# Part of the shared expert of layer 2 moved from the scan to the routing, experts' rows stored by tiles, and the layer 3 experts rearranged

## The edit

The layer 2 scan computes six of the shared expert's eight blocks (its stream of items is shorter, and fills the first gaps of every chunk). The other two are computed in the routing in pieces of 512 columns: 16 units, two before the ranking's matmuls and the rest behind them. The shared expert's weights stay in SBUF, and from the routing's end their tiles take the weights of every second routed expert. Each expert's 732 output rows are stored in six parts. In layer 3 the transposes and stores of the rows come partly before the scores, without the staging copies; the loops are unrolled, weights and gathered rows have three buffers, the first weights are loaded in the routing, and the experts overlap on TensorE.

```diff
 
-def layer2_scan(nc, sem, xT, cT, ident, hN, scores, Wx, Wh, bias, h0, Wr, ln_g, ln_b, W1s, W3s, W2s):
+def layer2_scan(nc, sem, xT, cT, ident, hN, scores, Wx, Wh, bias, h0, Wr, ln_g, ln_b,
+                shared_w, FC):
 
     STEPS = 32
...
     CT = COLS // P
     HALF = COLS // 2
-    E, F = Wr.shape[1], W1s.shape[1]
-    FC = F // P
...
+    WIDE = 512
+    WIDES = N // WIDE
+    OWN = FC - first_f
+    UNITS = WIDES * OWN
...
-                for e in range(2):
-                    load_w13(sp, e)
-                    load_w2(sp, e)
+                load_w13(sp, 0)
+                load_w2(sp, 0)
                 sp.wait_ge(zeroed, 16)
+                sp.wait_ge(ab_pre, UNITS)
+                load_w13(sp, 1)
+                sp.wait_ge(o_pre, WIDES)
+                load_w2(sp, 1)
...
+                def up(u):
+                    c, f = u // OWN, first_f + u % OWN
+                    if u >= 2:
+                        pe.wait_ge(hid_ready, u - 1)
+                    for w, dst in ((w1s, a_ps), (w3s, b_ps)):
+                        for k in range(KC):
+                            last = nc.tensor.matmul(dst[u % 2][:], w[:, k, f * P:(f + 1) * P],
+                                                    cT[:, k, c * WIDE:(c + 1) * WIDE], start=(k == 0), stop=(k == KC - 1))
+                    last.then_inc(ab_pre, 1)
+
+                def down(u):
+                    c, f = u // OWN, first_f + u % OWN
+                    if f == first_f and c:
+                        pe.wait_ge(x_ready, c)
+                    pe.wait_ge(hid_ready, u + 1)
+                    for k in range(KC):
+                        last = nc.tensor.matmul(o_ps[k][:], w2s[:, f, k * P:(k + 1) * P], hid[:, u % 2, :],
+                                                start=(f == first_f), stop=(f == FC - 1))
+                    if f == FC - 1:
+                        last.then_inc(o_pre, 1)
...
+                up(0)
+                up(1)
                 pe.wait_ge(masked, 1)
                 nc.tensor.matmul(t_ps[:], same.rearrange("p t b -> p (t b)"), m, start=True, stop=True)
                 nc.tensor.matmul(r_ps[:], lower.rearrange("p t b -> p (t b)"), m, start=True,
                                  stop=True).then_inc(ranked, 1)
                 pe.wait_ge(of_b_ready, 1)
...
+                nc.tensor.matmul(t_ps[:, 0:JE], earlier[:], of_b[:], start=True, stop=True)
+                nc.tensor.matmul(t_ps[:, JE:2 * JE], every[:], of_b[:], start=True, stop=True).then_inc(b_pre, 1)
+                for u in range(2, UNITS):
+                    down(u - 2)
+                    up(u)
+                for u in range(UNITS - 2, UNITS):
+                    down(u)
 
             @block.scalar
...
+                def shared(u):
+                    dve.wait_ge(sig_ready, u + 1)
+                    nc.vector.tensor_tensor(silu[:, u % 2, :], a_ps[u % 2][:], sig[:], ALU.mult).then_inc(silu_ready, 1)
+                    dve.wait_ge(silu_ready, u + 1)
+                    if u >= 2 and (u - 2) % OWN == OWN - 1:
+                        dve.wait_ge(o_pre, (u - 2) // OWN + 1)
+                    nc.vector.tensor_tensor(hid[:, u % 2, :], b_ps[u % 2][:], silu[:, u % 2, :],
+                                            ALU.mult).then_inc(hid_ready, 1)
+
+                def add(c):
+                    dve.wait_ge(o_pre, c + 1)
+                    for k in range(KC):
+                        x = xT[:, k, c * WIDE:(c + 1) * WIDE]
+                        last = nc.vector.tensor_tensor(x, o_ps[k][:], x, ALU.add)
+                    last.then_inc(x_ready, 1)
+
+                for u in range(UNITS):
+                    shared(u)
+                    if u >= OWN and u % OWN == 1:
+                        add(u // OWN - 1)
...
                                                     start=(f == 0), stop=(f == FC - 1))
                         last.then_inc(y_pre, 1)
 
             @block.scalar
             def _(act):
                 act.preload_act_table(ACT.Sigmoid)
-                act.nop().then_inc(y_out, 16)
...
                             nc.scalar.activation(sig[:, h, :], a_ps[h][:], ACT.Sigmoid).then_inc(sig_ready, 1)
 
-                    act.wait_ge(y_out, e * 16 + 16)
+                    if e:
+                        act.wait_ge(y_out, e * (RT * 16))
                     for r in range(RT):
                         act.wait_ge(y_pre, e * RT + (r + 1))
                         nc.scalar.activation(y[:, r, :], y_ps[r % 2][:], ACT.Copy).then_inc(y_done, 1)
-                    act.wait_ge(y_done, e * RT + RT)
-                    act.dma_start(ye[e * CAP:(e + 1) * CAP, :].rearrange("(t p) d -> p t d", p=RP), y[:]
-                                  ).then_inc(y_out, 16)
-                act.wait_ge(y_out, E * 16 + 16)
+                        if r:
...

...
-                    pe.wait_ge(staged, g + 1)
-                    pe.wait_ge(copied, g * 2 + 2)
-                    for t in range(TILES):
-                        for k in range(KC):
-                            last = nc.tensor.transpose(n_ps[t // 2][:, t % 2, k * P:(k + 1) * P],
-                                                       stage[:, k, t * P:(t + 1) * P], ident[:])
-                    last.then_inc(turned, 1)
+                for g in range(EARLY, GROUPS):
+                    turn(g)
                 pe.wait_ge(found, 1)
...
-                act.wait_ge(exp_in, 1)
-                nc.scalar.activation(prob[:], scores[:], ACT.Exp, bias=col[:, 1:2],
-                                     accum_out=col[:, 2:3]).then_inc(expd, 1)
-                act.nop().then_inc(rows_out, 16)
-                act.nop().then_inc(copied, 2)
-                with act.Fori(0, GROUPS) as g:
-                    act.wait_ge(turned, g + 2)
-                    act.wait_ge(rows_out, g * 16 + 16)
+                for g in range(GROUPS):
+                    if g == EARLY:
+                        act.wait_ge(exp_in, 1)
+                        nc.scalar.activation(prob[:], scores[:], ACT.Exp, bias=col[:, 1:2],
+                                             accum_out=col[:, 2:3]).then_inc(expd, 1)
+                    if g >= 2:
+                        act.wait_ge(rows_out[g % 2], g // 2 * 16)
                     for h in range(2):
-                        nc.scalar.activation(rows[:, 2 * h:2 * h + 2, :], n_ps[h][:], ACT.Copy).then_inc(copied, 1)
+                        act.wait_ge(turned, g * 2 + h + 1)
+                        nc.scalar.activation(rows[:, g % 2, 2 * h:2 * h + 2, :], n_ps[h][:],
+                                             ACT.Copy).then_inc(copied, 1)
...
                 nc.vector.tensor_scalar(col[:, 1:2], col[:, 0:1], -1.0, None, ALU.mult).then_inc(exp_in, 1)
-                dve.nop().then_inc(turned, 1)
-                with dve.Fori(0, GROUPS) as g:
-                    dve.wait_ge(turned, g + 1)
...
+                def gather(e):
+                    if e >= 3:
+                        pool.wait_ge(turned, e - 2)
+                    for q in range(PAIRS):
+                        nc.gpsimd.indirect_dma_start(
+                            out=got[:, e % 3, q, :], out_offset=None, in_=c_rows,
+                            in_offset=bass.IndirectOffsetOnAxis(ap=place[:, e, q:q + 1], axis=0),
+                            bounds_check=N - 1, oob_is_err=False).then_inc(s_got[e % 3], 16)
...
+                for e in range(3):
+                    gather(e)
+                for e in range(E):
+                    scatter(e)
+                    if e + 3 < E:
+                        gather(e + 3)
...
+                def turn(e):
+                    pe.wait_ge(s_got[e % 3], e // 3 * MOVED + MOVED)
+                    for q in range(PAIRS):
+                        for k in range(KC):
+                            last = nc.tensor.transpose(t_ps[k][:, q * P:(q + 1) * P],
+                                                       got[:, e % 3, q, k * P:(k + 1) * P], ident[:])
+                    last.then_inc(turned, 1)
+
+                def dense(e, w, src, dst, done):
+                    for m in range(KC):
+                        for k in range(KC):
+                            last = nc.tensor.matmul(dst[m][:], w[:, e % 3, k, m * P:(m + 1) * P], src[:, k, :],
+                                                    start=(k == 0), stop=(k == KC - 1))
+                    last.then_inc(done, 1)
+
+                def finish(e):
+                    pe.wait_ge(h2_ready, e + 1)
+                    for q in range(PAIRS):
+                        n = e * PAIRS + q
+                        if n >= 2:
+                            pe.wait_ge(res_ready, n - 1)
+                        for k in range(KC):
+                            last = nc.tensor.matmul(y_ps[q % 2][:], h2[:, k, q * P:(q + 1) * P], w3[:, e % 3, k, :],
+                                                    start=(k == 0), stop=(k == KC - 1))
+                        last.then_inc(y_pre, 1)
+
+                turn(0)
```

(161 more changed lines are left out.)

121 lines of the change are left out of this document (42 added, 79 removed).

## What the kernel has to compute

```
# layer 2: tanh scan, layer norm, 7 routed experts (top 2, capacity 732) and one shared expert of 1024 inner units
next_h = tanh(prev_h @ Wh + x_t @ Wx + b)
h = layernorm(scan(x)); gates, idx = softmax(top_k(h @ Wr, 2))
routed = combine(silu(xe @ W1[e]) * (xe @ W3[e]) @ W2[e])      # xe: rows sent to expert e
shared = silu(h @ W1s) * (h @ W3s) @ W2s
x = x + routed + shared
# layer 3: LSTM scan, then 16 experts; each takes its 64 best steps of every sequence
vals, idx = top_k(softmax(c @ Wg + bg over the steps), 64)
h = relu(tok @ w1 + b1); h = relu(h @ w2 + b2); out[idx] += (h @ w3 + b3) * vals
x = x + out
```

## Baseline

| | |
|---|---|
| time, median of 3 | 5562.97 us (5561.7 to 5568.07) |
| the profiled execution | 5563.88 us, its span 5562.1 us |
| TensorE busy over the span | 4676.4 us, 84% |
| TensorE busy, 2600 to 2700 (layer 2 scan) | 97.64 us |
| a matmul of 256 columns there (two start 0.86 us after two others) | 0.43 us |
| granted clock, 2400 to 2420 (scan, first chunks) | 0.50 |
| granted clock, 2600 to 2700 (scan) | 1.00 |
| end of layer 2's ranking on VectorE, first scatter | 3141, 3142 us |
| last layer 2 scatter to the first expert's transposes | about 3225 to 3245 us |
| layer 3 routing, from its first matmul | 5129.20 us |
| VectorE's top 64 in it, waiting for the staging copies before | about 17 us |
| one accumulating scatter, one gather, gap between issues (layer 3) | 1.55, 1.00, 0.30 us |
| TensorE per layer 3 expert, full clock: transposes, dense, dense, last | 1.04, 3.70, 3.70, 3.76 us |

### One profiled run, no edit

How to read it: one execution, slowest core, us unless ns; L and a number is a source line. 1 busy time by engine, 2 the same in 40 slices (tenths; PEclk the granted TensorE clock), 3 DMA queues, 4 the chain that set the end, 5 groups by cost and what they waited for, 6 DMA issues and landing times. The chain is left out here.

```text
span 5562.1 us, 204310 instructions
## 1 busy us (share of the span) xinstructions
PE 4676.4 (84%) x84710; PEld 3932.0 (71%) x84710; DVE 2462.3 (44%) x13849; ACT 1573.4 (28%) x9151; POOL 611.2 (11%) x597
## 2 busy tenths in 40 slices
PE   6775558999999999689999469965999999998565
PEld 5775137888888888578888346645999999997233
DVE  1113864455555555234444323325565655664221
ACT  2222222333333333222222011101444444443111
POOL 0000000111121111301000310022000000000254
PEclk9999765799999999869999779985555555555788
DMA  0000010243343434600000312212000000000243
GB/s 36 2 2 17 0 48 3 91 141 128 134 142 134 142 124 149 211 30 2 2 2 2 108 54 69 67 44 77 4 4 4 4 4 4 4 4 3 76 91 75
DMA packets 136905, 311.43 MB, mean 56 GB/s; under 512 B 17522, under 2 KB 104846, under 8 KB 120420
## 3 DMA queue, kind: packets, MB, share of 16 engines
q0 software_dynamic: 41856, 188.63, 10.8%
q1 hardware_dynamic: 89042, 104.96, 5.9%
q10 hardware_dynamic: 5138, 5.25, 0.3%
HBM read 238.61 MB, written 63.71 MB: 54 GB/s over the span
## 5 line engine op out<-in xcount | busy, mean ns | idle before, releaser
L319 PE MATMUL l_ifg<-l_lo,l_wp 128*128 128x8 f16 x12288 | 569.5, 169 | 3.1 <-DVE l_lo L414 3.0
L319 PE MATMUL l_ifg<-l_hi,l_wp 128*128 128x8 f16 x12288 | 560.4, 169 | 13.5 <-DVE l_hi L409 11.3
L319 PEld LDWEIGHTS l_ifg<-l_hi,l_wp 128*128 128x128 f16 x12288 | 451.5, 105 | 110.3 <-DVE l_hi L409 110.3
L319 PEld LDWEIGHTS l_ifg<-l_lo,l_wp 128*128 128x128 f16 x12288 | 462.6, 105 | 5.1 <-DVE l_lo L414 4.3
L363 ACT ACTIVATE l_s_if<-l_ifg 128x16 f32<-128x16 f32 x1024 | 187.6, 183 | 668.1 <-PE l_ifg L319 606.0
L1018 PE MATMUL l_ps_h<-l_rowsT,l_wbuf 128*128 128x128 f32 x1920 | 343.9, 298 | 23.2 <-issue 15.5
L398 DVE TENSOR_TENSOR l_fc<-l_s_if,l_cell 128x8 f32<-128x8 f32 x1024 | 171.2, 167 | 359.8 <-ACT l_s_if L363 358.3
L298 PE MATMUL l_ifg<-x_T,l_wx 128*128 128x128 f32 x768 | 293.8, 489 | 20.8 <-DVE l_wx L383 20.8
L1028 PE MATMUL l_ps_y<-l_wbuf,l_hid 128*128 128x256 f32 x960 | 298.1, 407 | 5.8 <-DVE l_y L1234 5.8
L1018 PEld LDWEIGHTS l_ps_h<-l_rowsT,l_wbuf 128*128 128x128 f32 x1920 | 271.3, 197 | 34.8 <-issue 20.3
L118 PE MATMUL l_pre<-l_hi,l_wp 128*128 128x8 f16 x4096 | 196.6, 171 | 105.6 <-ACT l_hi L211 105.6
(11 more groups left out here) (414 smaller groups left out, 11172.7 us busy)
## 6 DMA issues: line engine op xcount, KB each, us to landing
l2f_w<-in_L_ffn_W_dram SPq DMA_DIRECT2D x21, 1024.0 KB, 13.6
l_rows<-l_expert_in SPq DMA_DIRECT2D x120, 128.0 KB
l_expert_out<-l_y SPq DMA_DIRECT2D x120, 128.0 KB
l3e_w<-in_L_ffn_w_dram SPq DMA_DIRECT2D x48, 256.0 KB, 3.2
expert_in<-l2r_zeros SPq DMA_DIRECT2D x1, 5124.0 KB, 17.9
l2e_rows<-expert_in SPq DMA_DIRECT2D x7, 732.0 KB
expert_out<-l2e_y ACTq DMA_DIRECT2D x7, 732.0 KB
x_T<-in_xT_dram SPq DMA_DIRECT2D x1, 4096.0 KB, 13.9
```

Of the source, the lines that this page charges most:

```text
L319: last = nc.tensor.matmul(sums(p, g, m)[:, at:at + B], wp[:, part, k, cols(g, m)], state[j][:, k], start=False, stop=True, skip_group_chec ...
```

## Timing with the edit

The edit hardly moved the run time (+0.33%).

| | median us | range | ratio to the kernel before, 95% interval |
|---|---|---|---|
| before | 5562.97 | 5557.39 to 5568.07 | |
| after | 5583.74 | 5571.73 to 5591.35 | 1.0033, 1.0025 to 1.0041 |

The account below looks back on a forecast made before the run. TensorE was taken to limit the layer 2 scan, GpSimd's issues and TensorE layer 3's experts. From 5563 us: scan -33, routing +6, last store -14, layer 3 routing -22, its experts -105, giving 5395 us, range 5355 to 5432.

Parts of the forecast that it names:

- Layer 2's experts: Layer 2 expert stage: no term of its own in the sum; storing by tiles was counted only at the last store.
- First scatter to first expert: Layer 2 routing: moved blocks, about 76 us on TensorE, end about level with GpSimd's scatters; expert 1's weights load later: +6 us.
- Layer 3's experts: Layer 3 expert loop: rid of serial waits, GpSimd's issues and TensorE bind, 241 us instead of 346: -105 us.
- The scan: Layer 2 scan: stripped steps save 38 us, closing chunks 10 us, less 15 us for the clock: -33 us.
- the two closing chunks: Last two chunks of the layer 2 scan: a saving of 10 us.
- The stripped last eight steps: Last eight steps of layer 2 scan chunks: can't fall below about 0.98 us each, leaving 38 us of savings.
- the 15 charged for the clock: Layer 2 scan: if the clock drops in each bare tail, the next chunk starts slow; 15 us charged.
- The way named for a slower kernel: Layer 2 scan: clock stays 0.50 for whole chunks, items cost double, 217 us more, about 5610 us; chance of slower 0.02.
- Last store: End of layer 2's experts: storing by tiles leaves about 4 us of the store from 3697.11 to 3715.10: -14 us.
- Layer 3's routing: Layer 3 routing: loses its staging copies ahead of the top-k: -22 us.

## Review

### Why the prediction was wrong

Forecast: 5395 us (5355 to 5432), faster with 0.97. Measured: 5583.74 us. The step that failed: the forecast took the costliest engine of a stage as its time, and held waits between engines for removed or harmless. What the work costs on each engine was estimated well on the whole; what was missed is the order in which it stands in the engines' queues, in three places.

**The main cause.** The change does save 73 us (33 in the scan and ranking, 11 in layer 2's last store, 29 in layer 3's routing), and three stages whose waits come from the new orders take 86 us. Each of these waits is an instruction queued behind one that it doesn't need. With all of the work kept, one store per layer 2 expert gave 5547.94 us, the add to x one unit earlier 5553.14, layer 3's last product ahead of the next transposes 5487.04, and all three together 5430.78, against 5583.74 as changed and 5562.97 before.

- *Layer 2's experts: forecast no cost, measured +42 us.* The forecast looked at the stores in parts only at their end. They are issued from ScalarE's queue, while the 3 MB of weights for the expert after next are loading; the fourth of six held that queue for 4.3 us and the last two together for 8.4 us, and the next expert's sigmoids stand behind them. TensorE stopped for 6.1 to 6.4 us at five of the six changes of expert, and restarted at half clock. At the sixth, where no weights are loading, the last two stores took 0.67 us and TensorE did not stop. With one store per expert the stage went from 490.9 to 448.8 us. With six stores and the weights of experts 2 to 6 not loaded (the kernel leaves these loads out; a single time) it took 447.9 us, so it is the two together. The Trainium skill, DMA: Bandwidth & Descriptors, section "Issuing engines are not separate DMA queues", says that transfers started by different engines run on the same 16 DMA engines and interleave; the two traces agree as far as they go, since loads issued by SyncE decided whether the fourth store, issued by ScalarE, left in 0.23 or in 4.3 us. What resource the issue waits for, no run here shows.
- *First scatter to first expert: forecast +6 us, measured +28.* The term took TensorE's moved blocks to run without a gap, about 76 us in all, level with the scatters. They come in pairs of units (two blocks of 128 inner units for 512 columns). VectorE's program adds the finished columns to x behind the second unit of the next pair, and the next down matmuls need the PSUM tile that this add reads. So TensorE stood still for 3.3 us in each pair, which then took 13.9 to 16.9 us, and the last add came 33 us behind the last scatter. With the add one unit earlier a pair took 10.3 us (some 82 us in all, where the forecast had 76) and the stage 110.9 us, +3.8 on the kernel before: then the term is right. Part of the loss is the clock: behind a late gap its granted value was 0.50, and the same four matmuls took 3.78 instead of 1.98 us; 6 us later it was 0.99. The Trainium skill, TensorE: Matmul & The Clock Gate, Part 1, says that the throttled state is the default and activity releases it; that agrees with these numbers.
- *Layer 3's experts: forecast -105 us, measured +15.* This is the largest miss. The forecast added up what each engine does for an expert, took the largest sum, 13 us on GpSimd, and held the old serial waits for removed. They were moved. GpSimd issues the gather for expert e+2 behind the scatter of expert e-1; TensorE has the transposes of expert e+2 ahead of the last product of expert e; and that product feeds the next scatter. This closes a ring of scatter, gather, transposes and last product, one expert long, measured at 21.9 to 23.4 us. Three buffers don't help, since the ring runs through the order on the two engines. With the last product ahead of the transposes the stage took 267.7 us instead of 361.8, -78 on the kernel before. The forecast's 241 us are missed by another 27, since an expert then takes 15.2 us and not 13. GpSimd's own issues do take 12.85 us, as forecast. But a second ring is left, two experts long and 30.5 us round: it adds the two dense layers that stand behind the transposes, so every second expert still waits for its gather. That is read from the trace, and no run opens it.
- *The scan: forecast -33 us, measured as forecast, in part by luck.* First to last step went from 682.3 to 660.4 us, -21.9 (forecast 38 - 15 = 23), and the two closing chunks from 48.4 to 38.0 us, -10.4 (forecast 10). The stripped last eight steps gave 31 us instead of 38, and the rest of the chunks lost 10 us instead of the 15 charged for the clock: the two misses cancel. The clock does fall to 0.50 at the end of a chunk and comes back in the next, as the forecast had it. The way named for a slower kernel, a clock low for whole chunks, did not happen: the mean over the scan is 0.86.
- *Last store: forecast -14 us, measured -10.7* (18.0 to 7.3 us, where the forecast left 4 us without a row for it). It is bought with the 42 us above. *Layer 3's routing: forecast -22 us, measured -28.9.* Where the other 7 us come from was not tested.

With all three orders mended the stages differ from the kernel before by -30 in the scan and ranking, +4, 0 in layer 2's experts and last store, -29 and -78, with 2 us in the rest: its span is 5562.1 - 135.3 = 5426.8 us. That kernel gives up the 11 us of the last store, since it stores an expert's rows in one piece. The median of the changed kernel is 21 us above the old one, its profiled execution only 9; the executions of this kernel spread over 20 us (5571.73 to 5591.35), those of the others over 7 to 15 us. Where that comes from is open.

### What to carry to other kernels

When engines run ahead of each other with in-order queues, write down the ring before you take the largest sum: from an instruction through the buffer or semaphore that it needs, and through what stands ahead of it in its own queue, back to itself. More buffers do nothing if the ring closes through the queue order. Opening the shortest ring can leave a longer one that still binds: go on until every ring, divided by the experts that it spans, is under the costliest engine's time. Don't issue transfers from the queue of an engine whose next instruction is urgent, least of all while large loads are under way; the time that an issue holds the queue is in the rows of the queue.

### What the runs showed of the hardware

- Of six stores of 122 KB issued from ScalarE's queue while SyncE was loading weights in pieces of 1 MB, the first three left in 0.23 to 0.52 us each, the fourth held the queue for 3.2 to 4.4 us and the last two together for 8.3 to 9.5 us (one such load itself held SyncE's queue for 12.76 us). With no weights loading the fourth left in 0.23 us and the last two together in 0.67 to 2.05 us.
- In layer 2's routing TensorE stood still seven times for 3.33 us. Behind the first two gaps the next four matmuls took 1.98 us, behind the other five up to 3.78 us, with a granted clock of 0.50 behind the sixth.
- In the scan, where only the recurrent matmuls ran at the end of a chunk, the granted clock went from 1.00 over 0.82 to 0.50 in three successive windows of 4 us; by the records TensorE was busy for 3.17 us of the window with 0.82 and 3.72 us of the one with 0.50.
